# One more seven-product pair, sums partly made by accumulating DMA, and another order of the last joins

**Profile.** The page is one execution under the profiler, slowest core; times in us unless marked ns, Lnnn a source line. Parts: engine busy times, 40 slices in busy tenths (PEclk is TensorE's granted clock), DMA queues, the critical chain, the costliest instruction groups (busy, mean ns, idle before and its releaser), DMA issues.

```text
span 114.7 us, 1343 instructions
## 1 busy us (share of the span) xinstructions
PE 110.1 (96%) x531; PEld 90.6 (79%) x531; DVE 103.1 (90%) x101; ACT 64.1 (56%) x64; POOL 0.2 (0%) x4
## 2 busy tenths in 40 slices
PE   7799999999999999999999999999999999998981
PEld 7688888888888888888888888888888888886850
DVE  0567899999999999999999999999999999999952
ACT  4448874599932998059707950993199139231000
POOL 0000000000000000000000000000000000000000
PEclk9999999999999999999999999999999999999999
DMA  2999999999769683996839394857780000000000
GB/s 67 409 371 411 420 427 427 416 439 414 304 229 425 275 304 159 332 418 207 361 103 393 82 393 114 351 157 300 204 301 0 0 0 0 0 0 6 0 0 1
DMA packets 4342, 26.44 MB, mean 230 GB/s; under 512 B 748, under 2 KB 1008, under 8 KB 2416
## 3 DMA queue, kind: packets, MB, share of 16 engines
q1 hardware_dynamic: 4192, 26.22, 59.2%
q10 hardware_dynamic: 144, 0.13, 0.4%
HBM read 26.35 MB, written 0.00 MB: 230 GB/s over the span
## 4 chain that ended last, share of the span: by engine, by line
PE 90%; DVE 3%; DMA 3%; issue 1%; ACT 0%; DVEq 0%
PE x_acc L387 61%; PE q L426 16%; PE x_acc L426 12%; DMA raw<-features 3%; DVE x_acc L344 1%; PE q L518 1%; DVE sums L356 1%; DVE sums L353 1%; PE q L530 0%; ACT hi L214 0%; PE q L533 0%; DVE y L378 0%; DVE h_act L376 0%; DVE h_act L374 0%; DVE sums L358 0%
## 5 line engine op out<-in xcount | busy, mean ns | idle before, releaser
L266 DVE TENSOR_TENSOR lo<-raw,hi 128x2560 fp32r<-128x2560 f32 (+6 forms) x38 | 53.4, 1434 | 2.6 <-ACT hi L214 2.3
L214 ACT ACTIVATE hi<-raw 128x1280 fp32r<-128x1280 f32 (+5 forms) x45 | 43.8, 1031 | 7.0 <-DMA raw<-features 7.0
L387 PE MATMUL x_acc<-lo,hi 128*128 128x512 f32 x104 | 32.7, 390 | 0.0
L387 PE MATMUL x_acc<-hi 128*128 128x512 f32 (+1 forms) x106 | 28.7, 387 | 1.0 <-ACT hi L214 0.6
L387 PE MATMUL x_acc<-hi,lo 128*128 128x512 f32 x104 | 29.1, 389 | 0.0
L387 PEld LDWEIGHTS x_acc<-hi 128*128 128x128 f32 x106 | 19.6, 188 | 5.4 <-DVE hi L270 0.8
L250 ACT ACTIVATE hi<-sums 128x1280 fp32r<-128x1280 f32 x7 | 8.9, 1277 | 26.6 <-DVE sums L322 26.6
L387 PEld LDWEIGHTS x_acc<-lo,hi 128*128 128x128 f32 x104 | 19.5, 188 | 4.2 <-DVE lo L266 0.2
L387 PEld LDWEIGHTS x_acc<-hi,lo 128*128 128x128 f32 x104 | 19.5, 188 | 4.0
L338 DVE TENSOR_TENSOR lo<-sums,hi 128x2560 fp32r<-128x2560 f32 x7 | 19.7, 2819 | 0.2 <-ACT hi L252 0.2
L426 PE MATMUL q<-hi,lo 128*128 128x512 f32 x28 | 8.9, 389 | 0.0
(11 more groups left out here) (36 smaller groups left out, 47.0 us busy)
## 6 DMA issues: line engine op xcount, KB each, us to landing
raw<-features SPq DMA_DIRECT2D x15, 1280.0 KB, 5.5
raw<-features SPq DMA_DIRECT2D x9, 640.0 KB, 9.9
raw<-features SPq DMA_DIRECT2D x2, 256.0 KB, 3.5
par<-params SPq DMA_DIRECT2D x1, 131.0 KB, 5.5
raw<-features ACTq DMA_DIRECT2D x1, 128.0 KB, 3.3
h_bias<-bias_rows SPq DMA_DIRECT2D x2, 0.5 KB
y_bias<-bias_rows SPq DMA_DIRECT2D x1, 0.0 KB
out<-y SPq DMA_DIRECT2D x1, 2.0 KB
```

The costliest lines, as they stand in the source:

```text
L214: act.activation(hi[s][:, cols], raw[r][:, cols], ACT.Copy).then_inc(signal, 1)
L266: dve.tensor_tensor(lo[s][:, cols], raw[r][:, cols], hi[s][:, cols].bitcast(F32), ALU.subtract).then_inc(signal, n)
L387: return pe.matmul(x_acc[b][:, cols], w_part[s][:, at(t, slice(half * P, (half + 1) * P))], x_part[s][:, at(t, x_cols)], start=start, stop ...
```

**Old kernel.**

| | before |
|---|---|
| time, median of 3 | 116.46 us |
| profiled execution: its time, its span | 116.51 us, 114.7 us |
| TensorE busy, granted clock | 110.1 us (96%), 1.0 |
| VectorE busy | 103.1 us (90%) |
| ScalarE busy | 64.1 us (56%) |
| GpSimd busy | 0.2 us |
| DMA | 26.44 MB, mean 230 GB/s; 371 to 439 GB/s from 3 to 29 us |
| chain that ended last | TensorE 90%, VectorE 3%, DMA 3% |
| from 57.9 to 68.1 us, one P and one S pair | TensorE busy 10.20, VectorE 10.13, ScalarE 6.55 us; 235 GB/s |
| VectorE low part of 128x2560, of 128x1280 | 2.82 us, 1.49 us |
| ScalarE high part of 128x1280 | 1.26 us |
| load of one pair (1,280 KB), issue to landing | 5.5 us |

**Task.**

```python
out1 = white_features @ w_in.T + b_in        # 512 x 5120 times 5120 x 256, f32
out2 = black_features @ w_in.T + b_in
x = _clipped_relu(jnp.concatenate([out1, out2], axis=1))   # clip to 0..1
x = _clipped_relu(x @ w_h1.T + b_h1)         # 512 -> 32
x = _clipped_relu(x @ w_h2.T + b_h2)         # 32 -> 32
return x @ w_out.T + b_out                   # 32 -> 1
```

**Change tried.** The order of kinds gets an eighth S pair and has S at every even place from 4 to 18. The columns of the sums are grouped anew in two halves, each with slots or a tile of its own: SC, D1, SA, D3 (three slots) and SB, D2, SD, D4 (one). For the last six S pairs D1 and D3 are no longer made by VectorE: the sync queue loads B11 and B22 into the slot, and GpSimd issues two accumulating DMAs that add B12 from DRAM, one to B11 and one to B22. VectorE then splits its low parts of the plain blocks ahead of the other sums, and subtracts the low part of the sums in two halves. ScalarE takes the next plain pair between the two halves of the sums. At the end c12 is joined before c21_part is made.

```diff
-KINDS = "PPPPSPPSPPSPSPSPSPSP"
+KINDS = "PPPPSPSPSPSPSPSPSPSP"
...
-SC, D1, SB, D2, SA, D3, SD, D4 = columns(P, 512, P, 512, P, 512, P, 512)
+SC, D1, SA, D3, SB, D2, SD, D4 = columns(P, 512, P, 512, P, 512, P, 512)
+SUMS_1, SUMS_2 = slice(SC.start, D3.stop), slice(SB.start, D4.stop)
...
+    def by_dma(p):
+        return KINDS[p] == "S" and strassen.index(p) >= FIRST_BY_DMA
+    def n_by_dma(p):
+        return strassen.index(p) - FIRST_BY_DMA + 1
+    blocks_at = {(p - 1 if KINDS[p - 1] == "P" else p): p for p in range(pairs) if by_dma(p)}
...
-        sums = sb("sums", [P, pair_width], F32)
+        half_width = pair_width // 2
+        all_sums = sb("sums", [P, (SUM_SLOTS + 1) * half_width], F32)
+        sums_1 = [all_sums[:, s * half_width:(s + 1) * half_width] for s in range(SUM_SLOTS)]
+        sums_2 = all_sums[:, SUM_SLOTS * half_width:(SUM_SLOTS + 1) * half_width]
-        x_act = sb("x_act", [P, 4, batch], F32)
-        v_sum, u_sum, c21_part, c22_part = (sums[:, n * batch:(n + 1) * batch] for n in range(4))
+        v_sum, u_sum, c21_part, c22_part = (all_sums[:, n * batch:(n + 1) * batch] for n in range(4))
+        x_act = all_sums[:, 4 * batch:8 * batch].rearrange("p (b n) -> p b n", b=4)
...
                 p, t = divmod(n, TC)
                 sp.dma_start(raw[p][:, at(t, ALL)], pair_dram[p, :, at(t, ALL)]).then_inc(tile_loaded[n - 1], 16)
+            apart = B22.start - B11.start
             for p in range(RAW_SLOTS, pairs):
                 s = p % RAW_SLOTS
+                if p in blocks_at:
+                    q = blocks_at[p]
+                    k = strassen.index(q)
+                    if k >= SUM_SLOTS:
+                        sp.wait_ge(sums_lo, 2 * (k - SUM_SLOTS) + 1)
+                    b11_b22 = pair_dram[q, :, B11.start:B11.start + 2 * apart].rearrange("p (u v) -> p u v", u=2)
+                    d1_d3 = sums_1[k % SUM_SLOTS].rearrange("p (u v) -> p u v", u=2)
+                    sp.dma_start(d1_d3[:, :, D1], b11_b22[:, :, 0:batch]).then_inc(
+                        blocks_loaded[k % SUM_SLOTS], 16)
                 if p - RAW_SLOTS < EARLY:
                     sp.wait_ge(early_lo, 2 * ((p - RAW_SLOTS) * TC + 1))
                 elif KINDS[p - RAW_SLOTS] == "P":
                     sp.wait_ge(lo_ready, tiles_split(p - RAW_SLOTS, TC - 1))
                 else:
                     sp.wait_ge(plain_lo, 2 * strassen.index(p - RAW_SLOTS) + 2)
+                    sp.wait_ge(sums_made, 5 * strassen.index(p - RAW_SLOTS) + 6)
                 if p == first_s:
                     sp.dma_start(raw[s][:, at(0, ALL)], pair_dram[p, :, at(0, ALL)]).then_inc(half_loaded, 16)
                     sp.dma_start(raw[s][:, at(1, ALL)], pair_dram[p, :, at(1, ALL)]).then_inc(pair_loaded[s], 16)
...
                 for cols in HALVES:
                     high_part(part_slots[p][0], p, at(t, cols), early_hi)
+            def wait_for_pair(p):
+                if p >= RAW_SLOTS:
+                    act.wait_ge(pair_loaded[p % RAW_SLOTS], loads(p))
+                if slots_free_at[p]:
+                    act.wait_ge(pairs_used, slots_free_at[p])
+            def plain_pair(p):
+                wait_for_pair(p)
+                for t in range(TC):
+                    if p < RAW_SLOTS:
+                        act.wait_ge(tile_loaded[p * TC + t - 1], 16)
+                    high_part(part_slots[p][0], p % RAW_SLOTS, at(t, ALL), hi_ready)
             for p in range(EARLY, pairs):
                 r = p % RAW_SLOTS
-                if p == first_s:
-                    act.wait_ge(half_loaded, 16)
-                    for cols in PLAIN_0:
-                        high_part(part_slots[p][0], r, cols, half_hi)
-                if p >= RAW_SLOTS:
-                    act.wait_ge(pair_loaded[r], loads(p))
-                if slots_free_at[p]:
-                    act.wait_ge(pairs_used, slots_free_at[p])
                 if KINDS[p] == "P":
-                    for t in range(TC):
-                        if p < RAW_SLOTS:
-                            act.wait_ge(tile_loaded[p * TC + t - 1], 16)
-                        high_part(part_slots[p][0], r, at(t, ALL), hi_ready)
+                    if not by_dma(p - 1):
+                        plain_pair(p)
                 else:
                     plain, summed = part_slots[p]
-                    made = 5 * strassen.index(p) + 1
+                    k = strassen.index(p)
+                    made = 5 * k + 1
+                    if p == first_s:
+                        act.wait_ge(half_loaded, 16)
+                        for cols in PLAIN_0:
+                            high_part(plain, r, cols, half_hi)
+                    wait_for_pair(p)
                     if p == first_s:
                         act.activation(hi[plain][:, PLAIN_1], raw[r][:, PLAIN_1], ACT.Copy).then_inc(plain_hi, 2)
                     else:
                         for cols in PLAIN:
                             high_part(plain, r, cols, plain_hi)
-                    act.wait_ge(sums_made, made + 3)
-                    act.activation(hi[summed][:, 0:D2.stop], sums[:, 0:D2.stop], ACT.Copy).then_inc(sums_hi, 1)
+                    act.wait_ge(sums_made, made + 2)
+                    if by_dma(p):
+                        act.wait_ge(d1_summed, 16 * n_by_dma(p))
+                        act.wait_ge(d3_summed, 16 * n_by_dma(p))
+                    act.activation(hi[summed][:, SUMS_1], sums_1[k % SUM_SLOTS], ACT.Copy).then_inc(sums_hi, 1)
+                    if by_dma(p) and KINDS[p + 1] == "P":
+                        plain_pair(p + 1)
                     act.wait_ge(sums_made, made + 5)
-                    act.activation(hi[summed][:, D2.stop:D4.stop], sums[:, D2.stop:D4.stop], ACT.Copy).then_inc(sums_hi, 1)
+                    act.activation(hi[summed][:, SUMS_2], sums_2, ACT.Copy).then_inc(sums_hi, 1)
             act.wait_ge(last_plain_used, 1)
             act.activation(q1_copy, q1[:, :], ACT.Copy).then_inc(q1_copied, 1)
...
                     apart = B22.start - B11.start
                     b11_b22 = x[:, B11.start:B11.start + 2 * apart].rearrange("p (u v) -> p u v", u=2)[:, :, 0:batch]
                     b12_twice = x[:, B12].rearrange("p (u v) -> p u v", u=1).broadcast_to([P, 2, batch])
+                    sums_a = sums_1[k % SUM_SLOTS]
+                    by_half = sums_a.rearrange("p (u v) -> p u v", u=2)
+                    def low_parts():
+                        if slots_free_at[p]:
+                            dve.wait_ge(pairs_used, slots_free_at[p])
+                        dve.wait_ge(plain_hi, 2 * k + 2)
+                        if k:
+                            for cols in PLAIN:
+                                low_part(plain, r, cols, plain_lo)
+                        else:
+                            low_part(plain, r, PLAIN_1, plain_lo, 2)
                     if k:
-                        dve.wait_ge(sums_lo, k)
+                        dve.wait_ge(sums_lo, 2 * k)
                     else:
                         dve.wait_ge(half_loaded, 16)
-                        dve.tensor_tensor(sums[:, D1], x[:, B11], x[:, B12], ALU.add).then_inc(sums_made, 1)
+                        dve.tensor_tensor(sums_a[:, D1], x[:, B11], x[:, B12], ALU.add).then_inc(sums_made, 1)
                         for n, cols in enumerate(PLAIN_0):
                             dve.wait_ge(half_hi, n + 1)
                             low_part(plain, r, cols, half_lo)
                     dve.wait_ge(pair_loaded[r], loads(p))
-                    by_half = sums[:, :].rearrange("p (u v) -> p u v", u=2)
                     dve.tensor_tensor(by_half[:, :, SC], x[:, A11.start:A21.stop].rearrange("p (u v) -> p u v", u=2),
-                                      by_tile[:, :, A21], ALU.subtract).then_inc(sums_made, 1)
-                    if k:
+                                      by_tile[:, :, A21], ALU.subtract).then_inc(sums_made, 2 if by_dma(p) else 1)
+                    if by_dma(p):
+                        low_parts()
+                        dve.wait_ge(d1_summed, 16 * n_by_dma(p))
+                    elif k:
                         dve.tensor_tensor(by_half[:, :, D1], b11_b22, b12_twice, ALU.add).then_inc(sums_made, 1)
                     else:
-                        dve.tensor_tensor(sums[:, D3], x[:, B22], x[:, B12], ALU.add).then_inc(sums_made, 1)
+                        dve.tensor_tensor(sums_a[:, D3], x[:, B22], x[:, B12], ALU.add).then_inc(sums_made, 1)
                     dve.wait_ge(sums_made, made + 2)
-                    dve.tensor_tensor(sums[:, SB.start:D2.stop], sums[:, SC.start:D1.stop], x[:, A22.start:B22.stop],
+                    dve.tensor_tensor(sums_2[:, 0:P + batch], sums_a[:, SC.start:D1.stop], x[:, A22.start:B22.stop],
                                       ALU.add).then_inc(sums_made, 1)
                     dve.wait_ge(sums_made, made + 3)
```

(46 more changed lines are left out.)

**Outcome.** Change in run time: +3.4%.

| | before | changed |
|---|---|---|
| time, median (runs) | 116.44 us (6) | 120.31 us (6) |
| lowest to highest | 115.79 to 116.65 | 119.4 to 121.05 |
| ratio, 95% interval | | 1.0344 (1.0311 to 1.0377) |
| profiled execution: time, span | 116.51, 114.7 us | 119.64, 117.8 us |

The change made the kernel 3.4% slower, where 0.8% faster was forecast. The page of the changed kernel: part 3 (queues: packets, MB, share of the 16 DMA engines' span) and the first line of part 4 (the chain that ended last).

The account below looks back on a forecast made before the run. TensorE was taken to bound the kernel, VectorE as second limit. Matmuls -0.68, tail -0.45 and stall +0.2 sum to -0.93 us, so 115.5 us, range 115.0 to 116.4.

Parts of the forecast that it names:

- One more S pair takes 3 matmuls, 0.68 us, off TensorE's path: On TensorE, which runs without a gap, one S pair in place of a P pair saves 3 matmuls, 0.68 us.
- VectorE needs 9.7 to 9.8 us for P and S: VectorE's work for a P and an S pair falls from 10.9 us to 9.7 to 9.8, under TensorE's 10.2.
- A stall of 0.1 to 0.3 us at pair 6: At the extra S pair, VectorE ends at about 39.7 us, TensorE wants the last low part at 39.55: one stall.
- The additions start many microseconds ahead, and DMA rates of about 360 GB/s are reachable: The DMAs move about 360 GB/s together, where queues moved 371 to 439 early on, and start many microseconds ahead.
- ScalarE has room for the plain pair between the halves: ScalarE has 3.7 us free per 10.2 and can take the P pair between the two halves of the sums.
- About 0.45 us in the tail: In the tail, c21_part behind the join removes the wait of TensorE's second bank, saving about 0.45 us.
- The other side: each of the six DMA pairs holds VectorE for 0.4 us, 117.3 us: Accumulating DMAs land late or crowd the loads, VectorE waits 0.4 us per pair: about 117.3 us; slower given 0.11.
- Setting up GpSimd's queue may cost some tenths outside the span: Setting up GpSimd's queue may add some tenths of a microsecond outside the span, allowed for in the range.

**Why the prediction missed.**

The forecast was 115.5 us (115.0 to 116.4) and the change measured 120.31 us, from 116.44.

The main cause of the slowdown is one wait in GpSimd's program: it issues the two additions of an S pair only after both additions of the pair before have landed. A P pair is a plain pair of 24 matmuls, an S pair a seven-product pair of 21. From issue to landing the second addition takes 7.6 to 12.4 us, and the next one is issued 1.1 us after that, so a round takes 11.7 us on average (29.01 to 87.50 in five), while TensorE works through a P and an S pair in 10.2. Without the wait, and with semaphores for each slot, the kernel took 115.52 us (115.07 to 115.92, ratio 0.9921 to before); with those semaphores and the wait put back its four runs took 119.15 to 122.44 us (median 121.67).

- *One more S pair takes 3 matmuls, 0.68 us, off TensorE's path.* Right. In the kernel without the wait, TensorE goes from the start of the first S pair to that of the last in 71.40 us (27.21 to 98.61), before in 72.08 (26.68 to 98.76): 0.68 us less.
- *VectorE needs 9.7 to 9.8 us for P and S.* Right: 9.78 us where nothing holds it, though the terms given for it (8.13 + 2.8 - 1.22 + 0.16) add up to 9.87. With all sums on VectorE it was 10.94 us and the kernel took 121.22 us, so the additions are needed for the eighth S pair.
- *A stall of 0.1 to 0.3 us at pair 6.* None. In the changed kernel VectorE ended the low parts of that pair at 39.5 us and TensorE came to them at 40.8. With semaphores for each slot and the wait kept, in an execution where no tile was late, it was 38.7 us against 39.6. TensorE came when I had forecast it, VectorE ended a microsecond earlier.
- *The additions start many microseconds ahead, and DMA rates of about 360 GB/s are reachable.* This is the step that failed. The rate was right (362 to 367 GB/s in the kernel without the wait). But I counted bytes per cycle and the head start of the blocks' load, and never followed a single addition: issue, landing, and then the next issue that waits for it. The diff showed that wait, and no row of before had an addition's time; bytes alone did not bound it. The head start, which kept pairs 8 and 10 on time, shrank by 1.5 us a round on average (11.7 less 10.2). With plain copies in place of the additions, the wait kept, the second landed after 7.5 us (median) against 10.1 and the kernel took 115.58 us.
- *ScalarE has room for the plain pair between the halves.* Right while the sums are on time. When they are late, 2.4 us of plain work stand ahead of the second half, and VectorE waits for that: 1.78, 1.52 and 1.18 us.
- *About 0.45 us in the tail.* The order of joins alone on the kernel before gave 116.05 us against 116.36, 0.31 us; in the profiled executions the tail shrank by 0.62 us with it (15.94 to 15.32), and by 0.65 in the kernel without the wait. In the changed kernel this gain was lost, since VectorE reached the joins late and the tail grew by 1.09 us.
- *The other side: each of the six DMA pairs holds VectorE for 0.4 us, 117.3 us.* Additions that land late were the right mechanism; that they hold every pair alike was not, and the size was too small. The lateness piles up: three pairs show nothing at all, and three together 4.5 us.
- *Setting up GpSimd's queue may cost some tenths outside the span.* Not seen: the profiled time is 1.8 us longer than the span before (116.51 and 114.7) and after (119.64 and 117.8).

Without the wait the kernel stands at -0.84 us (115.52 against 116.36), near the sum of -0.93, but partly by luck. The two spans differ by 0.8 us (114.7 and 113.9), and that is made of 0.68 for the matmuls as forecast, 0.65 in the tail instead of 0.45, no stall instead of 0.2, and a first S pair that begins 0.53 us later (27.21 against 26.68), for which the sum had no term. Why it begins later is not shown.

The Trainium skill, DMA: Bandwidth & Descriptors, section "Why a DMA increments its semaphore by 16 and not by 1", says that two DMAs in flight must not share one semaphore, since completions of the later one can fill the count of the earlier, and asks for one semaphore for each slot in flight. That is what makes the wait needless here; the runs show its price, 119.15 to 122.44 us with it against 115.07 to 115.92 without, and no run here shows the overlap of counts itself.

The same page of the Trainium skill, section "Anatomy of one DMA — SWDGE (gpsimd) path", fits a DMA from GpSimd with 2.0 us plus its bytes at 436 GB/s. For the 262,144 bytes of one addition the estimate by that page of the Trainium skill is 2.6 us; the traces have 7.0 to 7.9 us for the second copy and 7.6 to 12.4 us for the second addition, with the other loads taking the DMA engines' whole time beside them, and the measurement decides.

**What to carry to other kernels.**

For a chain of DMAs in which each is issued after the one before has landed, compare the issue-to-landing time under load, plus the time to the next issue, with the cycle of the bound engine; bytes per cycle alone do not bound it. Look in a diff for waits whose only purpose is a shared counter; give each slot in flight its own, and take the wait out, since the semaphores alone change nothing. Work that is put between two halves of a late input delays the second half by its own length, so it belongs there only if the input has a margin.

**What the runs showed of the hardware.**

- In these runs an accumulating DMA cost the DMA engines twice a copy of the same bytes: 3.15 MB took 15.5% of 117.8 us, 172 GB/s, as additions (1728 packets in that queue), and 7.4% of 114.2 us, 373 GB/s, as copies (960 packets).
- In the kernel without the wait the DMA engines were full from 27 to 88 us (share 1.03 to 1.05 at 350 to 372 GB/s), and nothing came late enough to hold TensorE. A full share is no sign of a bound by itself.
- With the wait the times scatter by 3.3 us (119.15 to 122.44, 4 runs) and 1.7 us (119.4 to 121.05, 6 runs), without it by 0.9 us (115.07 to 115.92, 10 runs). The kernel before, whose chain is 90% TensorE, also scattered by 1.6 us (115.94 to 117.49, 27 runs), so it is not shown that a chain through DMA landings is the reason.
